# An image-and-text transformer layer on one core: the small operations of its feed-forward norms shared out anew between GpSimd and VectorE

## Chip, cores and metric

The kernel runs on one core of a Trainium2 chip, in one launch. The metric is the device time in microseconds (us); each number of the table below is one execution.

## What is computed

Eight images of 518 x 518 are cut into 1024 patches each and embedded to 192 features; 32 text tokens an image are looked up. The 1056 tokens an image go through one attention block and then through the part that matters here, a feed-forward with quantised activations and weights, 192 to 768 to 192:

```python
def rmsnorm(x, g):
    return x * jax.lax.rsqrt(jnp.mean(x * x, axis=-1, keepdims=True) + EPS) * g

def act_quant(x):
    scale = 127.0 / jnp.clip(jnp.max(jnp.abs(x), axis=-1, keepdims=True), 1e-05, None)
    return jnp.clip(jnp.round(x * scale), -128.0, 127.0) / scale

def bitlinear(x, w, g):
    xn = rmsnorm(x, g)
    xq = xn + jax.lax.stop_gradient(act_quant(xn) - xn)
    wq = w + jax.lax.stop_gradient(weight_quant(w) - w)
    return jnp.einsum('bsd,fd->bsf', xq, wq)
h = jax.nn.gelu(bitlinear(x, w1, g1), approximate=False)
return bitlinear(h, w2, g2)

# the caller
h = h + _L0_ffn_ref(_layernorm(h, axis=-1), w1, g1, w2, g2)
```

Each token thus needs, ahead of each of the two products, one factor that turns it into integers (q) and one that turns the product back (dq). Both come from a mean of squares, a largest absolute value and the mean of the weights' absolute values.

## The kernel before

Each engine runs its own list of instructions, written out by hand, and waits on semaphores. The program has three stages: embedding with the projections (to about 280 us), attention head by head (to about 969 us), and stage C. Stage C has the 66 tiles of 128 tokens in 22 groups of three (CGRP = 3, CG = 22). The function stage_c calls one function an engine for the steps i = -4 to 23: `norms` on GpSimd (POOL), `passes` on ScalarE (ACT), `elementwise` on VectorE (DVE), `products` on TensorE (PE), `stores_and_loads` on the DMA queue (SP). Within a step an engine's order is fixed, and each step works on several groups at once: the hidden layer of group i, the outputs of group i - 1, the tokens' norm of group i + 2, the attention's projection of group i + 3.

The path of one group through the engines, with the lines of the kernel before:

- VectorE: statistics (L1145), mean and variance mvC (L1150), centre (L1157), the largest value peak1 (L1162), the tokens' step m1 (L1169).
- GpSimd: from the variance floor1 (L775), var1 (L777), sd1 (L779), root1 (L780) and fac1 (L782); from m1 the inverse q1 (L788) and dq1 (L790).
- ScalarE: the tokens as integers (L904, three in a row, waiting for q1), their transposes copied (L911), gelu (L880, scaled by dq1), the square with its sum (L888), the hidden layer's transposes copied (L896).
- TensorE: transposes (L1556), up (L1570), transposes of the hidden layer (L1584), down (L1594, L1596); beside them the attention's projection (L1534, L1542) and the spreading of the softmax sums (L1523).
- VectorE on the hidden layer: the largest square (L1177), the step m2 (L1184), the scaling by q2 (L1193), the output with dq2 (L1200). Between these stand the attention's last steps (L1120, L1131, L1136).
- GpSimd on the hidden layer: floor2 (L796), ms2 (L798), q2 (L801), fac2 (L805), root2 (L807), both2 (L809), dq2 (L811).

GpSimd's small operations all have 128 partitions and 3 elements, one for each tile of the group. `ALU.pow` with a tile of 0.5, -0.5 or -1 gives root, inverse root and inverse. An instruction that needs what the one before it on the same engine wrote waits on a semaphore for it. In the names of trace and order the digit is left out (q, m, dq, floor, fac, root, both stand for both norms); "shared" is the large region in which most tiles lie.

Of the waits two matter: `dve.wait_ge(norm_step, g * 5 + 3)` ahead of m1 needs floor1, var1 and sd1, and GpSimd's list begins stage C with a wait for the integer form of w1 (`pool.wait_ge(weights_step, W1_STEPS)`), since fac1 is scaled by wscale. VectorE makes wscale and winv (L1271, L1272) from the weights' sums well ahead of stage C, and the integer weights (L1093 to L1095) just ahead of the first m1.

## Time and profile before

| what | value |
|---|---|
| median of 3 runs | 1285.13 us (1284.32 to 1292.07) |
| profiled execution | 1284.64 us, its span 1282.8 us |
| PE busy | 1141.0 us, 89% |
| DVE busy | 981.7 us, 77% |
| ACT busy | 788.9 us, 61% |
| POOL busy | 386.3 us, 30% |

Busy shares are averages over three stages with different limits. The profile page also has the span in 40 slices of 32 us; stage C is the last ten or so. Start times are in us from the start of the span.

### The profile page before, as it was taken

What the parts mean: (1) busy time and instruction counts of PE and PEld (TensorE: products, weight loads), DVE (VectorE), ACT (ScalarE), POOL (GpSimd) and SP (SyncE); (2) the same over time, 40 slices, a digit from 0 to 9 for tenths busy, and PEclk for the clock granted to TensorE, in tenths of its full rate; (3) what the DMA queues carried; (4) which work ended last, traced back from release to release, by engine and by line L of the source; (5) the groups of instructions that cost most, each with busy time, mean ns of one, the idle gap of its engine ahead of it and who ended that gap; (6) DMA issues with size and microseconds to landing.
All of it is one profiled execution on the core that took longest, in us unless ns stands there. A gap on an engine that the chain in (4) does not pass through costs nothing.

```text
span 1282.8 us, 39330 instructions
## 1 busy us (share of the span) xinstructions
PE 1141.0 (89%) x15183; PEld 759.5 (59%) x15183; DVE 981.7 (77%) x2176; ACT 788.9 (61%) x1595; POOL 386.3 (30%) x1056
## 2 busy tenths in 40 slices
PE   6869999989999999999999999999988777767775
PEld 6658888845555555555555555555545555555554
DVE  2435555469989998899888999898947887887874
ACT  0211221215887888878888888888746766765774
POOL 5000010011121211211212122111105777775673
PEclk8979999968999999999999999999987988887978
DMA  9357777721403224132141321413201021210100
GB/s 277 68 150 215 214 222 207 209 78 36 88 23 73 61 44 87 30 69 65 41 82 34 72 66 35 83 39 101 60 10 38 26 77 44 69 59 14 49 29 28
DMA packets 84719, 104.94 MB, mean 82 GB/s; under 512 B 18200, under 2 KB 72633, under 8 KB 82587
## 3 DMA queue, kind: packets, MB, share of 16 engines
q1 hardware_dynamic: 84450, 102.39, 31.3%
q8 instruction: 115, 1.88, 0.6%
q14 instruction: 58, 0.48, 0.1%
q0 software_dynamic: 96, 0.20, 0.0%
HBM read 64.03 MB, written 37.81 MB: 79 GB/s over the span
## 4 chain that ended last, share of the span: by engine, by line
PE 64%; DVE 13%; POOL 11%; issue 4%; ACT 4%; DMA 2%; SPq 1%; POOLq 0%; DVEq 0%; ACTq 0%
PE psum L1498 20%; PE psum L1469 12%; PE psum L1304 9%; DVE blocks L1088 4%; PE psum L1336 4%; PE psum L1475 3%; PE psum L1430 3%; DVE textmax L1077 2%; PE psum L1407 2%; POOL dq L811 2%; POOL sd L779 2%; PE psum L1342 2%; PE psum L1413 2%; POOL root L780 1%; PE psum L1410 1%
## 5 line engine op out<-in xcount | busy, mean ns | idle before, releaser
L942 ACT ACTIVATE shared<-psum 128x512 f32<-128x512 f32 x960 | 505.5, 583 | 137.4 <-PE psum L1475 112.3
L1088 DVE TENSOR_REDUCE blocks<-psum 128x4 f32<-128x512 f32 (+1 forms) x768 | 422.9, 615 | 51.6 <-PE psum L1430 51.6
L1469 PE MATMUL psum<-qs,ks 51*128 51x512 bf16 (+7 forms) x1728 | 327.9, 280 | 9.6
L1498 PE MATMUL psum<-shared,vs 128*9 128x160 f32 (+8 forms) x6144 | 283.7, 295 | 0.0
L1430 PE MATMUL psum<-ks,qs 51*128 51x512 bf16 (+1 forms) x960 | 223.2, 324 | 6.4 <-DVE textmax L1077 6.1
L1475 PE MATMUL psum<-below,halves 64*128 64x64 bf16 (+3 forms) x1920 | 206.8, 195 | 0.0
L1469 PEld LDWEIGHTS psum<-qs,ks 51*128 51x128 bf16 x1728 | 128.5, 94 | 129.7 <-ACT shared L942 78.5
L1498 PEld LDWEIGHTS psum<-shared,vs 128*9 128x9 f32 x6144 | 131.1, 90 | 73.3 <-issue 49.8
L1475 PEld LDWEIGHTS psum<-below,halves 64*128 64x128 bf16 x1920 | 149.4, 95 | 26.0 <-issue 0.6
L1304 PE MATMUL psum<-shared 128*128 128x192 f32 x768 | 137.1, 337 | 22.7 <-DMA shared<-in_xT 19.3
L742 POOL COPY nmsort<-nmax 128x4 f32<-128x4 f32 x96 | 17.9, 186 | 448.3 <-DVE nmax L1067 447.8
L1304 PEld LDWEIGHTS psum<-shared 128*128 128x128 f32 x768 | 130.5, 198 | 23.3 <-issue 23.3
L1082 DVE TENSOR_REDUCE blocks<-psum 128x4 f32<-128x512 f32 x192 | 131.9, 687 | 2.1 <-PE psum L1413 2.0
L994 DVE TENSOR_TENSOR shared<-psum,shared 128x192 f32<-128x192 f32 x64 | 22.6, 356 | 110.6 <-PE psum L1304 110.1
L1177 DVE CUSTOM_DVE_ANT_0 shared<-shared,g2sq 128x768 f32<-128x768 f32 x66 | 61.3, 952 | 40.4 <-ACT shared L888 40.3
L1430 PEld LDWEIGHTS psum<-ks,qs 51*128 51x128 bf16 x960 | 76.3, 94 | 21.8 <-DVE textmax L1077 11.7
L880 ACT ACTIVATE shared<-psum,dq 128x768 f32<-128x768 f32 x66 | 59.4, 900 | 35.8 <-PE psum L1570 35.1
L837 ACT COPY shared<-psum 96x512 f32<-96x512 f32 (+1 forms) x34 | 17.7, 570 | 96.5 <-PE psum L1327 96.5
L1584 PE MATMUL psum<-identf,shared 128*128 128x128 f32 x396 | 67.2, 316 | 11.0 <-ACT shared L896 9.7
L1407 PE MATMUL psum<-ks,qs 51*128 51x128 bf16 x768 | 75.3, 219 | 1.1 <-ACT shared L844 1.0
L1410 PE MATMUL psum<-above,halves 64*128 64x512 bf16 x192 | 74.4, 388 | 0.0
L1193 DVE SCALAR_TENSOR_TENSOR shared<-shared,q,g2b 128x768 f32<-128x768 f32 x66 | 66.5, 1010 | 1.7 <-PE psum L1584 1.0
(158 smaller groups left out, 1834.3 us busy)
## 6 DMA issues: line engine op xcount, KB each, us to landing
shared<-in_xT SPq DMA_DIRECT2D x15, 1536.0 KB, 8.6
context<-av SPq DMA_DIRECT2D x96, 118.1 KB, 1.9
qs<-q_parts SPq DMA_DIRECT2D x96, 99.0 KB
ks<-k_parts SPq DMA_DIRECT2D x96, 99.0 KB
embedded<-shared SPq DMA_DIRECT2D x16, 384.0 KB, 9.1
shared<-embedded SPq DMA_DIRECT2D x8, 768.0 KB, 5.1
q_parts<-shared SPq DMA_DIRECT2D x16, 288.0 KB, 2.7
k_parts<-shared SPq DMA_DIRECT2D x16, 288.0 KB, 3.6
```

The lines of the kernel that those rows point to most:

```text
L942: nc.scalar.activation(w32[:, n * BANK:n * BANK + CHUNK_W[n]], s2P[(seq * NS2 + n) % RING3][:, 0:CHUNK_W[n]], ACT.Exp).then_inc(exp_done, 1)
L1082: nc.vector.tensor_reduce(ends, by_block.rearrange("p (i e) k -> p i e k", e=2), AX_X, ALU.max, negate=True).then_inc(s1_read, 1)
L1088: nc.vector.tensor_reduce(blocks[:, x, at:at + many], by_block[:, 0:many], AX_X, ALU.max, negate=True).then_inc(s1_read, 1)
L1193: nc.vector.scalar_tensor_tensor(out=wC[:, n % RING2], in0=gl[:, g % RING2, k], scalar=q2[:, g, k:k + 1], in1=g2b[:], op0=ALU.mult, op1=AL ...
L1304: last = mm(convP[t % RING2], xt[:, half, k, t * P:t * P + P], convw[:, k, :], start=k == 0, stop=k == KT - 1)
L1407: mm(place[:, P * i:P * i + P], q[:, P * t:P * t + P], kk[:, P * t:P * t + P], start=i == 0, stop=True, skip_group_check=True)
L1410: mm(place, halves[half:half + HALF, 1:3].rearrange("p a c -> p (a c)"), above[half:half + HALF], start=False, stop=True, skip_group_check ...
L1430: last = mm(place[:, at:at + hi - lo], q[:, P * t:P * t + P], kk[:, lo:hi], start=True, stop=True, skip_group_check=True)
L1469: last = mm(place[:, at:at + w], kk[:, keys], q[:, P * j + a:P * j + a + w], start=True, stop=True, skip_group_check=True)
L1475: last = mm(place[:, at:at + wide], halves[half:half + HALF, rows[0]:rows[1]].rearrange("p a c -> p (a c)"), below[half:half + HALF, first ...
L1498: last = mm(place, value, mine, start=j == (NT if c == 0 else NT - 1), stop=True, skip_group_check=True)
L1584: last = nc.tensor.transpose(x2TP[:, f // 3, f % 3 * P:f % 3 * P + P], wC[:, n % RING2, f * P:f * P + P], identf[:])
```

## The change

The norms' small operations are computed by other formulas, and some on another engine.

- Tokens' norm, GpSimd: floor1, sd1 and fac1 remain, fac1 now being floor1 to the power -0.5, so var1, root1 and the scaling by wscale go. q1 and dq1 go to VectorE, right behind m1: a reciprocal and one scalar_tensor_tensor with the new per-program factor wroot. m1 now waits for all three steps.
- Hidden norm, GpSimd: floor2, ms2, q2 and dq2 remain, dq2 now being both2 to the power 0.5. fac2 and root2 go. VectorE gets inv2 (a reciprocal of ms2) and both2 behind m2, and m2 waits for ms2 too.
- Order on GpSimd: in each step the hidden group's four operations stand ahead of the tokens' norm two groups on. The wait for the integer weights ahead of the first group goes.
- VectorE makes the two columns of wroot behind winv. One memset (a tile of -1) goes from GpSimd's start.

ScalarE, TensorE and the DMA queue keep their instructions. The core of the diff:

```diff
-W1_STEPS = FOLD_STEPS + 2 + 3
+W1_STEPS = FOLD_STEPS + 4 + 3
...
             def norms_of_tokens(g):
-                var = mvC[:, g * CGRP:g * CGRP + CGRP, 1]
                 pool.wait_ge(aggrC_done, g * CGRP + CGRP)
                 own_wait(pool)
-                nc.gpsimd.tensor_scalar(floor1[:, g], var, LN_RMS * FLOOR, LN_REST * FLOOR, ALU.mult, ALU.add
-                                        ).then_inc(norm_step, 1)
-                nc.gpsimd.tensor_scalar(var1[:, g], var, LN_RMS, LN_REST, ALU.mult, ALU.add).then_inc(norm_step, 1)
-                pool.wait_ge(norm_step, g * 5 + 2)
+                nc.gpsimd.tensor_scalar(floor1[:, g], mvC[:, g * CGRP:g * CGRP + CGRP, 1], LN_RMS * FLOOR, LN_REST * FLOOR,
+                                        ALU.mult, ALU.add).then_inc(norm_step, 1)
+                pool.wait_ge(norm_step, g * 3 + 1)
                 nc.gpsimd.tensor_tensor(sd1[:, g], floor1[:, g], halfpos[:], ALU.pow).then_inc(norm_step, 1)
-                nc.gpsimd.tensor_tensor(root1[:, g], var1[:, g], halfneg[:, 0:CGRP], ALU.pow).then_inc(norm_step, 1)
-                pool.wait_ge(norm_step, g * 5 + 4)
-                nc.gpsimd.tensor_scalar(fac1[:, g], root1[:, g], wscale[:, 0:1], None, ALU.mult).then_inc(norm_step, 1)
-
-            def scales_of_tokens(g):
-
-                pool.wait_ge(m1_done, g + 1)
-                own_wait(pool)
-                nc.gpsimd.tensor_tensor(q1[:, g], m1[:, g], lessone[:], ALU.pow).then_inc(q1_ready, 1)
-                pool.wait_ge(norm_step, g * 5 + 5)
-                nc.gpsimd.tensor_tensor(dq1[:, g], m1[:, g], fac1[:, g], ALU.mult).then_inc(dq1_ready, 1)
+                nc.gpsimd.tensor_tensor(fac1[:, g], floor1[:, g], halfneg[:, 0:CGRP], ALU.pow).then_inc(norm_step, 1)
...
+            def factors_of_hidden(g):
+
                 pool.wait_ge(m2_done, g + 1)
                 own_wait(pool)
                 nc.gpsimd.tensor_tensor(q2[:, g], m2[:, g], halfneg[:, 0:CGRP], ALU.pow).then_inc(q2_ready, 1)
-
-            def factors_of_hidden(g):
-                pool.wait_ge(ms_step, g * 2 + 2)
-                nc.gpsimd.tensor_tensor(fac2[:, g], ms2[:, g], halfneg[:, 0:CGRP], ALU.pow).then_inc(dq2_step, 1)
...
+                pool.wait_ge(both2_done, g + 1)
+                nc.gpsimd.tensor_tensor(dq2[:, g], both2[:, g], halfpos[:], ALU.pow).then_inc(dq2_ready, 1)
 
             def norms(i):
-                if is_group(i + 1, 1):
-                    scales_of_tokens(i + 1)
                 if is_group(i):
                     squares_of_hidden(i)
+                    factors_of_hidden(i)
                 if is_group(i + 2, 1):
                     norms_of_tokens(i + 2)
-                if is_group(i):
-                    factors_of_hidden(i)
-
-            pool.wait_ge(weights_step, W1_STEPS)
+
             norms_of_tokens(0)
-            scales_of_tokens(0)
             stage_c(norms)
...
             def step_of_tokens(g):
 
                 dve.wait_ge(peak1_done, g + 1)
-                dve.wait_ge(norm_step, g * 5 + 3)
+                dve.wait_ge(norm_step, g * 3 + 3)
                 nc.vector.scalar_tensor_tensor(out=m1[:, g], in0=peak1[:, g], scalar=1.0 / 127.0, in1=sd1[:, g], op0=ALU.mult,
                                                op1=ALU.max).then_inc(m1_done, 1)
+                dve.wait_ge(m1_done, g + 1)
+                nc.vector.reciprocal(q1[:, g], m1[:, g]).then_inc(q1_ready, 1)
+                nc.vector.scalar_tensor_tensor(out=dq1[:, g], in0=m1[:, g], scalar=wroot[:, 0:1], in1=fac1[:, g], op0=ALU.mult,
+                                               op1=ALU.mult).then_inc(dq1_ready, 1)
...
             def step_of_hidden(g):
 
                 dve.wait_ge(peak2_done, g * CGRP + CGRP)
-                dve.wait_ge(ms_step, g * 2 + 1)
+                dve.wait_ge(ms_step, g * 2 + 2)
                 nc.vector.scalar_tensor_tensor(out=m2[:, g], in0=peaksq[:, g * CGRP:g * CGRP + CGRP], scalar=1.0 / 127.0 ** 2,
                                                in1=floor2[:, g], op0=ALU.mult, op1=ALU.max).then_inc(m2_done, 1)
+                nc.vector.reciprocal(inv2[:, g], ms2[:, g]).then_inc(inv2_done, 1)
+                dve.wait_ge(m2_done, g + 1)
+                dve.wait_ge(inv2_done, g + 1)
+                nc.vector.scalar_tensor_tensor(out=both2[:, g], in0=m2[:, g], scalar=wroot[:, 1:2], in1=inv2[:, g], op0=ALU.mult,
+                                               op1=ALU.mult).then_inc(both2_done, 1)
...
             def output(n):
                 g, k = divmod(n, CGRP)
-                dve.wait_ge(dq2_step, g * 4 + 4)
+                dve.wait_ge(dq2_ready, g + 1)
...
+            link(nc.vector.tensor_scalar(wroot[:, 0:1], wscale[:, 0:1], FLOOR ** 0.5, None, ALU.mult))
+            link(nc.vector.tensor_tensor(wroot[:, 1:2], wscale[:, 1:2], wscale[:, 1:2], ALU.mult))
```

GpSimd before, in the middle of stage C. Twelve of the fourteen instructions of a step, from the hidden group's first to the next step's tokens' scales:

```order
L796 TENSOR_SCALAR floor<-sumsq 128x3 [waits squared]
L798 TENSOR_SCALAR ms<-sumsq 128x3
L801 TENSOR_TENSOR q<-m,halfneg 128x3 [waits m2_done]
L775 TENSOR_SCALAR floor<-mvC 128x3 [waits aggrC_done]
L777 TENSOR_SCALAR var<-mvC 128x3
L779 TENSOR_TENSOR sd<-floor,halfpos 128x3 [waits norm_step]
L780 TENSOR_TENSOR root<-var,halfneg 128x3
L782 TENSOR_SCALAR fac<-root,wscale 128x3 [waits norm_step]
L805 TENSOR_TENSOR fac<-ms,halfneg 128x3 [waits ms_step]
L807 TENSOR_TENSOR root<-m,q 128x3 [waits q2_ready]
L809 TENSOR_TENSOR both<-root,fac 128x3 [waits dq2_step]
L811 TENSOR_SCALAR dq<-both,wscale 128x3 [waits dq2_step]
```

The two that are not shown follow, the tokens' scales q (L788) and dq (L790). GpSimd now, the whole step:

```order
L784 TENSOR_SCALAR floor<-sumsq 128x3 [waits squared]
L786 TENSOR_SCALAR ms<-sumsq 128x3
L792 TENSOR_TENSOR q<-m,halfneg 128x3 [waits m2_done]
L794 TENSOR_TENSOR dq<-both,halfpos 128x3 [waits both2_done]
L774 TENSOR_SCALAR floor<-mvC 128x3 [waits aggrC_done]
L777 TENSOR_TENSOR sd<-floor,halfpos 128x3 [waits norm_step]
L778 TENSOR_TENSOR fac<-floor,halfneg 128x3
```

The step has half as many instructions, dq2 stands ahead of the tokens' norm, and nothing of GpSimd waits for m1 any more. VectorE before, from the hidden step m2 to the tokens' step m1 and one further:

```order
L1184 SCALAR_TENSOR_TENSOR m<-peaksq,floor 128x3 [waits ms_step,peak2_done]
L1157 SCALAR_TENSOR_TENSOR shared<-shared,mvC,g1b 128x192 [waits aggrC_done,shifted]
L1145 BN_STATS bnC<-shared 128x6 [waits aggrC_done,h2_ready]
L1200 SCALAR_TENSOR_TENSOR shared<-psum,dq,shared 128x192 [waits down_done,dq2_step]
L1157 SCALAR_TENSOR_TENSOR shared<-shared,mvC,g1b 128x192 [waits aggrC_done,shifted] x2
L1193 SCALAR_TENSOR_TENSOR shared<-shared,q,g2b 128x768 [waits x2T_done,gelu_done,q2_ready]
L1200 SCALAR_TENSOR_TENSOR shared<-psum,dq,shared 128x192 [waits down_done,dq2_step]
L1193 SCALAR_TENSOR_TENSOR shared<-shared,q,g2b 128x768 [waits x2T_done,gelu_done,q2_ready]
L1131 TENSOR_TENSOR shared<-psum,shared 128x192 [waits proj_done]
L1162 TENSOR_REDUCE peak<-shared 128x3 [waits centred]
L1145 BN_STATS bnC<-shared 128x6 [waits aggrC_done,h2_ready]
L1169 SCALAR_TENSOR_TENSOR m<-peak,sd 128x3 [waits norm_step,peak1_done]
```

VectorE now, the start of the same piece, with inv2 and both2:

```order
L1166 SCALAR_TENSOR_TENSOR m<-peaksq,floor 128x3 [waits ms_step,peak2_done]
L1168 RECIPROCAL inv<-ms 128x3
L1171 SCALAR_TENSOR_TENSOR both<-m,wroot,inv 128x3 [waits inv2_done,m2_done]
L1135 SCALAR_TENSOR_TENSOR shared<-shared,mvC,g1b 128x192 [waits aggrC_done,shifted]
L1123 BN_STATS bnC<-shared 128x6 [waits aggrC_done,h2_ready]
```

and its end, with q1 and dq1 ahead of the third scaling of the hidden layer:

```order
L1123 BN_STATS bnC<-shared 128x6 [waits aggrC_done,h2_ready]
L1147 SCALAR_TENSOR_TENSOR m<-peak,sd 128x3 [waits norm_step,peak1_done]
L1150 RECIPROCAL q<-m 128x3 [waits m1_done]
L1151 SCALAR_TENSOR_TENSOR dq<-m,wroot,fac 128x3
L1180 SCALAR_TENSOR_TENSOR shared<-shared,q,g2b 128x768 [waits x2T_done,gelu_done,q2_ready]
```

Between these two pieces VectorE's order is as before.

## Rows read from the trace of the kernel before

**Rows 1.** Page, part 2: busy tenths of GpSimd in 40 equal slices of the span.

```profile
POOL 5000010011121211211212122111105777775673
```

**Rows 2.** Sums of two stretches: length, busy us and instructions by engine, granted clock, DMA.

```profile
980.01:1202.78 222.77, 169.05 (x1062) 124.28 (x1061) 184.81 (x463) 147.79 (x256) 157.83 (x224) 0.87 0.16 48
1202.78:1256.60 53.82, 38.75 (x236) 29.44 (x235) 39.21 (x96) 36.91 (x65) 39.66 (x57) 0.78 0.07 23
```

**Rows 3.** Chain of waits, 1099 to 1113 us: start, us on the chain, what.

```profile
1102.93 0.88 POOL q L801
...
1104.69 1.50 POOL sd L779
...
1108.06 0.89 POOL fac L805
...
1109.55 2.04 POOL dq L811
1111.59 0.85 POOL q L788
```

**Rows 4.** Who waited for whom, VectorE, 980.01 to 1202.78: us in total, times, longest.

```profile
DVE shared L1177 <- ACT shared L888: 27.9, 14, 2.5
DVE shared L1200 <- PE psum L1596: 4.0, 8, 1.5
```

**Rows 5.** ScalarE in order of time, at 1112 us: start, us; in brackets idle before.

```profile
1112.47 1.14 ACT L904 ACTIVATE shared<-shared,q 128x192 f16<-128x192 f32 x3 [2.74 <-POOL q L788]
```

**Rows 6.** VectorE in order of time, the pass that begins at 1102.58.

```profile
1102.58 0.17 DVE L1184 SCALAR_TENSOR_TENSOR m<-peaksq,floor 128x3 f32<-128x3 f32 x1
...
1104.47 1.01 DVE L1193 SCALAR_TENSOR_TENSOR shared<-shared,q,g2b 128x768 f32<-128x768 f32 x1
...
1105.93 1.01 DVE L1193 SCALAR_TENSOR_TENSOR shared<-shared,q,g2b 128x768 f32<-128x768 f32 x1
...
1108.05 0.14 DVE L1169 SCALAR_TENSOR_TENSOR m<-peak,sd 128x3 f32<-128x3 f32 x1
...
1108.11 1.01 DVE L1193 SCALAR_TENSOR_TENSOR shared<-shared,q,g2b 128x768 f32<-128x768 f32 x1
...
1109.67 0.95 DVE L1177 CUSTOM_DVE_ANT_0 shared<-shared,g2sq 128x768 f32<-128x768 f32 x1
...
1115.17 0.96 DVE L1177 CUSTOM_DVE_ANT_0 shared<-shared,g2sq 128x768 f32<-128x768 f32 x1 [1.99 <-ACT shared L888]
...
1116.30 0.17 DVE L1184 SCALAR_TENSOR_TENSOR m<-peaksq,floor 128x3 f32<-128x3 f32 x1
```

**Rows 7.** VectorE in order of time, at 933 us.

```profile
933.07 0.17 DVE L1272 RECIPROCAL winv<-wscale 128x2 f32<-128x2 f32 x1
934.46 0.45 DVE L1120 TENSOR_TENSOR cxn<-shared,psum 108x288 f32<-108x288 f32 x1 [1.22 <-PE psum L1523]
```

**Rows 8.** VectorE in order of time, at 957 us: two instructions, the second needing the first.

```profile
957.26 1.01 DVE L1093 TENSOR_SCALAR w1f<-w1f,winv 96x1536 f32<-96x1536 f32 x1
958.30 0.95 DVE L1094 TENSOR_SCALAR w1f<-w1f 96x1536 f32<-96x1536 f32 x1
```

**Rows 9.** GpSimd in order of time, the last group.

```profile
1265.83 0.86 POOL L796 TENSOR_SCALAR floor<-sumsq 128x3 f32<-128x3 f32 x1 [6.24 <-ACT shared L888]
1266.77 0.19 POOL L798 TENSOR_SCALAR ms<-sumsq 128x3 f32<-128x3 f32 x1
```

**Rows 10.** Who waited for whom, ScalarE, 1202.78 to 1256.6.

```profile
ACT shared L904 <- POOL q L788: 9.8, 4, 2.7
```

**Rows 11.** VectorE in order of time, at 962 us.

```profile
962.02 0.16 DVE L1169 SCALAR_TENSOR_TENSOR m<-peak,sd 128x3 f32<-128x3 f32 x1 [1.78 <-POOL sd L779]
```

**Rows 12.** VectorE in order of time, the pass that begins at 1191.18.

```profile
1191.18 0.16 DVE L1184 SCALAR_TENSOR_TENSOR m<-peaksq,floor 128x3 f32<-128x3 f32 x1
...
1201.65 0.96 DVE L1177 CUSTOM_DVE_ANT_0 shared<-shared,g2sq 128x768 f32<-128x768 f32 x1 [0.58 <-ACT shared L888]
```

**Rows 13.** VectorE by line, 980 to 1202.8: busy us, mean ns, idle before.

```profile
L1108 DVE RECIPROCAL rsums<-sums 96x1152 f32<-96x1152 f32 x1 | 7.3, 7318 | 0.0
```

More of the change, by code:

```diff
@@ L236, in early_fusion_kernel @@
         halfpos = sb("halfpos", [P, CGRP])
-        lessone = sb("lessone", [P, CGRP])
         idx_sb = sb("idx_sb", [P, TXT_TILES], I32)
@@ L256, in early_fusion_kernel @@
         winv = sb("winv", [P, 2])
+        wroot = sb("wroot", [P, 2])
         shared = sb("shared", [P, SHARED])
@@ L331, in early_fusion_kernel @@
         sumsq, peaksq = sb("sumsq", [P, CT]), sb("peaksq", [P, CT])
-        var1, floor1, sd1, root1, fac1, peak1, m1, q1, dq1 = (sb(name, [P, CG, CGRP]) for name in (
-            "var1", "floor1", "sd1", "root1", "fac1", "peak1", "m1", "q1", "dq1"))
-        ms2, floor2, fac2, m2, q2, root2, both2, dq2 = (sb(name, [P, CG, CGRP]) for name in (
-            "ms2", "floor2", "fac2", "m2", "q2", "root2", "both2", "dq2"))
+        floor1, sd1, fac1, peak1, m1, q1, dq1 = (sb(name, [P, CG, CGRP]) for name in (
+            "floor1", "sd1", "fac1", "peak1", "m1", "q1", "dq1"))
+        ms2, inv2, floor2, m2, q2, both2, dq2 = (sb(name, [P, CG, CGRP]) for name in (
+            "ms2", "inv2", "floor2", "m2", "q2", "both2", "dq2"))
         idx_loaded, gathered = sem("idx_loaded"), sem("gathered")
@@ L383, in early_fusion_kernel @@
         squared, peak2_done, ms_step, m2_done = sem("squared"), sem("peak2_done"), sem("ms_step"), sem("m2_done")
-        q2_ready, dq2_step, w_ready = sem("q2_ready"), sem("dq2_step"), sem("w_ready")
+        q2_ready, dq2_ready, w_ready = sem("q2_ready"), sem("dq2_ready"), sem("w_ready")
+        inv2_done, both2_done = sem("inv2_done"), sem("both2_done")
         x2T_done, x2T_copied, down_done, out_done = sem("x2T_done"), sem("x2T_copied"), sem("down_done"), sem("out_done")
@@ L700, in _ @@
             nc.gpsimd.memset(halfpos[:], 0.5).then_inc(const_late, 1)
-            nc.gpsimd.memset(lessone[:], -1.0).then_inc(const_late, 1)
             nc.gpsimd.memset(qs[:].rearrange("p k m t -> p (k m t)").bitcast(F32), 0.0).then_inc(rows_filled, 1)
@@ L721, in _ @@
             nc.gpsimd.tensor_tensor(g2sq[:], g2b[:], g2b[:], ALU.mult).then_inc(squares_of_g2, 1)
-            pool.wait_ge(const_late, 4)
+            pool.wait_ge(const_late, 3)
             def three_parts(step, whole, rest, parts):
@@ L801, in squares_of_hidden @@
                 nc.gpsimd.tensor_tensor(q2[:, g], m2[:, g], halfneg[:, 0:CGRP], ALU.pow).then_inc(q2_ready, 1)
-            def factors_of_hidden(g):
-                pool.wait_ge(ms_step, g * 2 + 2)
-                nc.gpsimd.tensor_tensor(fac2[:, g], ms2[:, g], halfneg[:, 0:CGRP], ALU.pow).then_inc(dq2_step, 1)
-                pool.wait_ge(q2_ready, g + 1)
-                nc.gpsimd.tensor_tensor(root2[:, g], m2[:, g], q2[:, g], ALU.mult).then_inc(dq2_step, 1)
-                pool.wait_ge(dq2_step, g * 4 + 2)
-                nc.gpsimd.tensor_tensor(both2[:, g], root2[:, g], fac2[:, g], ALU.mult).then_inc(dq2_step, 1)
-                pool.wait_ge(dq2_step, g * 4 + 3)
-                nc.gpsimd.tensor_scalar(dq2[:, g], both2[:, g], wscale[:, 1:2], None, ALU.mult).then_inc(dq2_step, 1)
+                pool.wait_ge(both2_done, g + 1)
+                nc.gpsimd.tensor_tensor(dq2[:, g], both2[:, g], halfpos[:], ALU.pow).then_inc(dq2_ready, 1)
             def norms(i):
-                if is_group(i + 1, 1):
-                    scales_of_tokens(i + 1)
                 if is_group(i):
                     squares_of_hidden(i)
+                    factors_of_hidden(i)
                 if is_group(i + 2, 1):
                     norms_of_tokens(i + 2)
-                if is_group(i):
-                    factors_of_hidden(i)
-            pool.wait_ge(weights_step, W1_STEPS)
             norms_of_tokens(0)
-            scales_of_tokens(0)
             stage_c(norms)
```

## Prediction

> **What bounds the kernel now.** I read the page first, then the stage that the change touches, then one pass of it, engine by engine.
>
> The page has GpSimd nearly idle for most of the program and at five to seven tenths in the last ten slices [rows 1]. So the change can matter only in the last quarter, the feed-forward stage, whose steady part runs from 980 to 1257 us. The sums of two stretches [rows 2] show no engine full there: over 16 passes (one is the distance from one m L1184 to the next) and 222.8 us VectorE is busy 184.8, GpSimd 157.8 with 224 instructions, 14 a pass, ScalarE 147.8. When nobody is full, a ring of waits sets the time, and the chain of waits shows it [rows 3]: after m L1184 on VectorE comes GpSimd alone, from 1102.93 to 1112.44: the hidden group's q, the norms of tokens two groups on, the hidden group's factors, at last q L788, on which the next L904 waits. That is 9.5 us of a pass of 13.7 (m at 1102.58, the next at 1116.30 [rows 6]). Both neighbours pay: VectorE waits 27.9 us in 14 waits for the square that follows L904 [rows 4], and ScalarE waits 2.74 us at one L904 [rows 5].
>
> Inside the pass of 1102.58 to 1116.30, VectorE's only gap is the 1.99 us ahead of L1177 at 1115.17 [rows 6]. Its own work is thus 13.72 - 1.99 = 11.7 us. It is the next bound, and close.
>
> **The change, part by part.**
>
> *The ring through GpSimd is cut.* q1 and dq1 move to VectorE right behind m L1169, which stands at 1108.05 [rows 6]; q L788 ended at 1112.44. q1 would be there by about 1108.6, near 3.8 us sooner, and L904 can start as soon as ScalarE is free, 2.74 us sooner [rows 5]. The wait of 27.9 us has no reason left once the ring is shorter than VectorE's own work: I credit all of it. VectorE also waits 4.0 us at output L1200 for a product of TensorE, 1.5 of it at once [rows 4]; the short ones follow the pause in which TensorE too waits for L904. I credit 2.5 and leave 1.5. Sum: -30.4 us.
>
> *Four small operations come onto VectorE* (q1, dq1, inv2, both2), which is now the bound, so they count in full. The trace has no reciprocal of 128x3. The nearest is that of 128x2, 0.17 us [rows 7]. The two scalar_tensor_tensors are like L1169 and L1184: the next instruction starts 0.06 after L1169 (1108.05, 1108.11) [rows 6], so a small operation in a row costs about 0.1. One that needs its predecessor's result starts 0.03 after the predecessor's end (1.01 from 957.26, next 958.30) [rows 8]: some 0.2. There are two of each kind: 2 x 0.1 + 2 x 0.2 = 0.6 a pass, bounded by 0.3 (all overlapped) and 4 x 0.2 = 0.8. For 16 passes: +9.6.
>
> *VectorE's m1 now waits for all three norm steps*, and those stand behind the hidden group's two powers on GpSimd. Behind this wait on VectorE are q1, dq1, the third hidden scaling L1193 and everything after; L904 waits for it too. From the end of m2 (1102.75) to m1 (1108.05) is 5.3, with 0.3 for the new small operations 5.6 us. GpSimd must do in that time: q2 (starts 0.18 later, 0.88), dq2, floor1, sd1, fac1. A power is 0.89 undisturbed and 1.50 beside a long L1193; a tensor_scalar is 0.19 or 0.86 [rows 3, 9]. All short: 0.18 + 0.88 + 4 gaps of 0.08 + 0.89 + 0.19 + 2 x 0.89 = 4.2, no wait. dq2 at 0.9, floor1 at 0.86 and both last powers at 1.50: 6.1, hence 0.5 of waiting. Which holds turns on whether sd1 gets in ahead of the second L1193 (1105.93), which starts 0.45 after the end of the first [rows 6], about when sd1 would. I take the middle, 0.3 a pass: +4.8, with 0 and 0.6 as bounds.
>
> Here a rule can be weighed. The power at 1104.69 began inside L1193 (1104.47 to 1105.48) and took 1.50; that at 1108.06 began 0.05 ahead of an L1193 and took 0.89 [rows 3, 6]. The Trainium skill (SBUF — State Buffer, section "SBUF: two separate sides") has GpSimd and a VectorE instruction with two SBUF inputs contend for an exclusive pair of ports, where whoever starts first keeps it and the other fully blocks. For GpSimd as the loser the rows agree. For VectorE they don't: L1193 at 1108.11 took 1.01, as the others did. By the rows the sum has no such term; by the rule the pass would be longer by up to a power, which is the third rival.
>
> *Passes from 1202.78 to 1256.60.* VectorE has less to do there (39.2 busy in 53.8 us [rows 2]), and ScalarE's waits for q, 9.8 us in 4 [rows 10], are what goes. In the first of these passes VectorE's own work is still the longer by about 0.6. The wait for fac1 is hidden here by ScalarE's own work. Sum: -9.2.
>
> *The entry.* The first group's norms no longer wait for the integer weights. VectorE stood 1.78 us at its first m1 for sd [rows 11], with the projections that TensorE needs queued behind it. That goes, and q1 and dq1 cost 0.4 there: -1.4. The two wroot operations stand at 933.2, in front of a gap of over 1 us (winv ends at 933.24, the next starts at 934.46 [rows 7]): nothing while that gap lasts, 0.3 without it.
>
> *The end.* In the last group m2 waits for ms2 as well as floor2, 0.28 us more (1266.69 to 1266.96) [rows 9], and the scalings wait for q2 behind it: +0.3. dq2, one power after q2 in place of four operations, is done before its output is due, as it was.
>
> Everything else removed from GpSimd (var1, root1 and its scaling, fac2, root2, both2, dq1) is already in the cut of the ring and brings nothing more. In total -30.4 + 9.6 + 4.8 - 9.2 - 1.4 + 0.3 = -26.3 us. The profiled execution took 1284.64 (span 1282.8), 0.5 below the median. 1284.6 - 26.3 = **1258 us**.
>
> **The pass that tests this already.** Once in the old kernel VectorE came late for another reason and the ring had slack: from 1191.18 to 1202.78 the pass took 11.60 us with 0.58 of waiting [rows 12]. So the other engines can follow a pass of 11.0 to 11.6. The forecast asks less of them: 222.8 - 30.4 + 14.4 = 206.8 us for 16 passes, and without the 7.3 us reciprocal of the last sums [rows 13], which only one has, 12.5 a pass.
>
> **Rivals.**
>
> *1. The small operations are cheaper and the powers slip in.* 0.3 a pass for the four and no wait at m1: 9.6 less, 1248. For it: L1193 follows L1169 after 0.06 us [rows 6]. Against: two of them need a result just written.
>
> *2. A wait takes the place of the old one on VectorE.* Its outputs L1200 wait for the down product, TensorE's down product waits for the output before, and at a shorter pass this pair has less slack. The price by the longest seen is 1.5, by the mean 0.5 a wait [rows 4]; at 0.7 in each of 16 passes +11: 1269. Against it is the pass at 1191.
>
> *3. The rule of the ports.* A power in front of a VectorE operation with two inputs holds it up. Taken as one such meeting a pass, for 0.7 of the 0.89 us of a power, +11: 1269. Against it is the L1193 at 1108.11. The rule is that of the page cited above.
>
> *4. Slower: GpSimd's new order makes fac1 late in every pass.* If dq2 takes 2.04, as dq L811 did at 1109.55, and the other powers 1.7, m1 waits 1.06 + 2.12 + 0.95 + 2 x 1.76 - 5.6 = 2.1 us. The first part then changes by -30.4 + 9.6 + 16 x 2.1 = +12.8. In the later passes the delay passes ScalarE's own work and eats 5 of the 9.2. With entry and end: +7.5, 1292. It ends above the old time once the wait is over about 1.6 us a pass. For it: the 2.04 is in the trace. Against: that operation met two L1177 in a row, and dq2 now stands where only short operations of VectorE are.
>
> *5. The change does not reach the ring*, another wait having been as long all along: 1284. The 2.74 and 27.9 us both end at GpSimd's q, so hardly.
>
> **How the numbers follow.** Forecast 0.66, with its own range of 1251 to 1265 (small operations 0.4 to 0.8 a pass, m1's wait 0 to 0.6). Rival 1 0.16, rival 2 0.11, rival 3 0.03, rival 4 0.03, rival 5 0.01. The range of 1247 to 1268 takes in rival 1 and what of rival 2 costs up to 0.6 a pass. What a measurement of this kernel can tell from no change is about 1%, 13 us: faster by more 0.94, within 0.04, slower 0.02.
>
> **What the new profile would show.** Right: no wait of L904 for GpSimd; the waits of L1177's line for the square below 5 us in total over the 16 passes; a pass of 11.8 to 12.6 us; 7 instructions a pass on GpSimd; VectorE over nine tenths busy in the stage. m1's line shows waits for GpSimd's fac between 0 and 0.6 us each. The first m1 has no wait. Wrong: waits at m1 over 1 us (rival 4), at output for TensorE over 0.5 in most passes (rival 2), L1193's line with a mean well over 1.01 us (rival 3). What would make the whole wrong is a ring that I have not seen, of ScalarE and TensorE, longer than 12 us; the rows on either give no sign of one.

## The result, and the profile after

The changed kernel takes **1244.66 us** (median of 4 runs, 1244.09 to 1250.4), the kernel before 1285.59 in the same comparison: a ratio of 0.9677, with an interval of 0.964 to 0.9715. The forecast was 1258 with a range of 1247 to 1268. The direction, the cut of the ring and the new bound came out as forecast, but the gain is 41 us and not 26, and the time lies just below the range: most of the difference lies in two terms of the sum, VectorE's own work and its wait at m1. The profiled execution took 1244.4 us with a span of 1242.6, which is 40.2 shorter than before.

First GpSimd's slices on the page, to be read against [rows 1]. Ahead of them stands VectorE's row of the same table.

```profile
DVE  2435555549998988999889898898994899999995
...
POOL 5001000111122122121221212212110334433451
```

GpSimd has gone from five to seven tenths to three to five in the last slices, and VectorE stands mostly at nine. On the page's chain of the work that ended last, VectorE's share is now 23% and GpSimd's 1%, where they were 13% and 11%.

The sums of the same two stretches follow, from the first m (now L1166) to the 17th and from there to the 21st, as in [rows 2]. The columns are length, then busy us and instructions of PE, PEld, DVE, ACT and POOL, then clock and DMA.

```profile
979.69:1174.39 194.70, 145.44 (x1061) 106.30 (x1060) 188.85 (x527) 148.95 (x256) 78.85 (x112) 0.96 0.19 55
1174.39:1216.79 42.40, 32.30 (x244) 22.61 (x242) 40.37 (x113) 36.64 (x64) 22.02 (x28) 1.00 0.09 29
```

The 16 passes fell from 222.77 to 194.70 us, and in them VectorE is busy 188.85, or 0.97 of the time. Its idle time fell from 222.77 - 184.81 = 37.96 us to 5.85. GpSimd has 112 instructions, 7 a pass, and half its former work. The granted clock of TensorE rose from 0.87 to 0.96, and from 0.78 to 1.00 in the second stretch; TensorE pauses less there, and VectorE hardly waits for it, as the next list shows.

All that VectorE waited for in the first of these stretches (in total, times, longest), against [rows 4]:

```profile
DVE cxn L1098 <- PE psum L1512: 1.4, 1, 1.4
DVE shared L1109 <- PE psum L1523: 1.1, 1, 1.1
DVE m L1147 <- POOL fac L778: 0.4, 1, 0.4
```

The waits for the square (27.9 us) and at the output (4.0 us) are both gone altogether. The two waits of 1.4 and 1.1 belong to the last attention sums and were there before. The third is the wait that the change adds: it shows once in 16 passes. ScalarE had waited for q in each of the 16 passes, and 9.8 us more in the four later ones [rows 10]. Its line for the 16 passes of the kernel before:

```profile
ACT shared L904 <- POOL q L788: 38.6, 16, 3.0
```

Its waits in both stretches now hold none for q:

```profile
ACT shared L858 <- PE psum L1559: 37.8, 43, 2.9
ACT shared L889 <- PE psum L1545: 10.9, 1, 10.9
ACT shared L874 <- PE psum L1573: 0.4, 1, 0.4
```

One pass of VectorE in order of time, from one m L1166 to the next, to be laid beside [rows 6] (start, us, what):

```profile
1083.87 0.16 DVE L1166 SCALAR_TENSOR_TENSOR m<-peaksq,floor 128x3 f32<-128x3 f32 x1
1083.95 0.17 DVE L1168 RECIPROCAL inv<-ms 128x3 f32<-128x3 f32 x1
1084.23 0.22 DVE L1171 SCALAR_TENSOR_TENSOR both<-m,wroot,inv 128x3 f32<-128x3 f32 x1
1084.37 0.41 DVE L1135 SCALAR_TENSOR_TENSOR shared<-shared,mvC,g1b 128x192 f32<-128x192 f32 x1
1084.70 0.35 DVE L1123 BATCH_NORM_STATS2 bnC<-shared 128x6 f32<-128x192 f32 x1
1084.97 0.40 DVE L1187 SCALAR_TENSOR_TENSOR shared<-psum,dq,shared 128x192 f32<-128x192 f32 x1
...
1085.94 1.01 DVE L1180 SCALAR_TENSOR_TENSOR shared<-shared,q,g2b 128x768 f32<-128x768 f32 x1
1086.87 0.41 DVE L1187 SCALAR_TENSOR_TENSOR shared<-psum,dq,shared 128x192 f32<-128x192 f32 x1
1087.20 1.00 DVE L1180 SCALAR_TENSOR_TENSOR shared<-shared,q,g2b 128x768 f32<-128x768 f32 x1
...
1089.32 0.14 DVE L1147 SCALAR_TENSOR_TENSOR m<-peak,sd 128x3 f32<-128x3 f32 x1
1089.49 0.18 DVE L1150 RECIPROCAL q<-m 128x3 f32<-128x3 f32 x1
1089.58 0.19 DVE L1151 SCALAR_TENSOR_TENSOR dq<-m,wroot,fac 128x3 f32<-128x3 f32 x1
1089.69 1.01 DVE L1180 SCALAR_TENSOR_TENSOR shared<-shared,q,g2b 128x768 f32<-128x768 f32 x1
...
1094.59 0.17 DVE L1128 BATCH_NORM_AGGREGATE mvC<-bnC 128x2 f32<-128x6 f32 x1
1094.68 0.93 DVE L1159 CUSTOM_DVE_ANT_0 shared<-shared,g2sq 128x768 f32<-128x768 f32 x1
...
1095.64 0.16 DVE L1166 SCALAR_TENSOR_TENSOR m<-peaksq,floor 128x3 f32<-128x3 f32 x1
```

The pass takes 11.77 us and no row between has a wait in brackets. From m L1166 to the centre L1135 it is 0.50 us, where it was 0.11 (the centre then stood at 1102.69), and from m L1147 to the scaling 0.37, where it was 0.06: at their own places the four small operations cost 0.39 + 0.31 = 0.7 us a pass. But other steps got shorter. These are the rows of the kernel before around the same first output, which stood in the gap that [rows 6] leaves out:

```profile
1103.03 0.35 DVE L1145 BATCH_NORM_STATS2 bnC<-shared 128x6 f32<-128x192 f32 x1
1103.48 0.42 DVE L1200 SCALAR_TENSOR_TENSOR shared<-psum,dq,shared 128x192 f32<-128x192 f32 x1
...
1105.60 0.42 DVE L1200 SCALAR_TENSOR_TENSOR shared<-psum,dq,shared 128x192 f32<-128x192 f32 x1
```

From the statistics to the output it was 0.45 us and is 0.27; from the first scaling (1104.47) to the next output it was 1.13 and is 0.93. Before, both outputs began after the end of the instruction ahead of them, by 0.10 us (1103.38 to 1103.48) and 0.12 us (1105.48 to 1105.60), gaps too short to stand among the waits; now both begin before that end, by 0.08 us each. The last square shows the same: at 1094.68 it begins 0.08 us before its neighbour's end, where the one of 1115.17 [rows 6] began after a wait.

GpSimd in order of time, one step of the kernel after:

```profile
1095.99 0.85 POOL L792 TENSOR_TENSOR q<-m,halfneg 128x3 f32<-128x3 f32 x1 [2.01 <-DVE m L1166]
1096.81 0.85 POOL L794 TENSOR_TENSOR dq<-both,halfpos 128x3 f32<-128x3 f32 x1
1097.74 1.04 POOL L774 TENSOR_SCALAR floor<-mvC 128x3 f32<-128x3 f32 x1
1098.87 0.85 POOL L777 TENSOR_TENSOR sd<-floor,halfpos 128x3 f32<-128x3 f32 x1
1099.68 1.00 POOL L778 TENSOR_TENSOR fac<-floor,halfneg 128x3 f32<-128x3 f32 x1
1105.29 0.20 POOL L784 TENSOR_SCALAR floor<-sumsq 128x3 f32<-128x3 f32 x1 [4.61 <-ACT shared L866]
1105.57 0.19 POOL L786 TENSOR_SCALAR ms<-sumsq 128x3 f32<-128x3 f32 x1
```

sd, at 1098.87, began 0.10 us ahead of VectorE's second scaling (1098.97), so it took 0.85 and not the 1.50 that the forecast had weighed; over the 16 passes its mean is 0.89. fac ended at 1100.68, 0.4 us ahead of the m that needs it (1101.09).

### The profile page after: what moved, and what is told of

It reads as the page before. It is cut to its first block, busy times and chain, and to the rows that moved or that the text cites. A ratio compares the mean times of both kernels' runs of the same rounds, so it can differ in the third digit from the quotient of the medians.

```text
span 1242.6 us, 39265 instructions
## 1 busy us (share of the span) xinstructions
PE 1111.7 (89%) x15183; PEld 735.9 (59%) x15183; DVE 988.5 (80%) x2266; ACT 789.3 (64%) x1595; POOL 282.8 (23%) x901
## 4 chain that ended last, share of the span: by engine, by line
PE 65%; DVE 23%; issue 6%; DMA 2%; SPq 2%; ACT 1%; POOL 1%; DVEq 0%; ACTq 0%; POOLq 0%
PE psum L1487 21%; PE psum L1458 12%; PE psum L1293 9%; PE psum L1325 4%; DVE blocks L1066 4%; PE psum L1464 3%; PE psum L1419 3%; DVE shared L1159 3%; DVE textmax L1055 3%; DVE shared L1180 2%; PE psum L1396 2%; PE psum L1331 2%; PE psum L1402 2%; DVE shared L1187 1%; PE psum L1399 1%
## 5 line engine op out<-in xcount | busy, mean ns | idle before, releaser
L1419 PEld LDWEIGHTS psum<-ks,qs 51*128 51x128 bf16 x960 | 76.3, 94 | 21.8 <-DVE textmax L1055 11.7
L1180 DVE SCALAR_TENSOR_TENSOR shared<-shared,q,g2b 128x768 f32<-128x768 f32 x66 | 66.5, 1011 | 1.1 <-POOL q L792 0.7
L1325 PE MATMUL psum<-shared,wqkv 97*96 97x512 f32 (+3 forms) x136 | 65.0, 624 | 2.3 <-ACT shared L815 2.3
L1573 PE MATMUL psum<-identf,shared 128*128 128x128 f32 x396 | 58.5, 286 | 7.2 <-ACT shared L874 4.7
```

What stands on the lines that cost most here:

```text
L1180: nc.vector.scalar_tensor_tensor(out=wC[:, n % RING2], in0=gl[:, g % RING2, k], scalar=q2[:, g, k:k + 1], in1=g2b[:], op0=ALU.mult, op1=AL ...
L1325: last = mm(qkP[which][:, 0:cols], wqkv[0:DH + a, a, which, :], zT[0:DH + a, a, 0:cols], start=a == 0, stop=a == 1)
L1419: last = mm(place[:, at:at + hi - lo], q[:, P * t:P * t + P], kk[:, lo:hi], start=True, stop=True, skip_group_check=True)
```

## The experiments

Of a profile, "passes" below are the 16 from the first m of the hidden layer, then the four after them, in us; "entry" is the time from the reciprocal of the last sums at about 926 us to that first m (before 54.33, after 52.79).

**1. GpSimd's order.** The changed kernel with its queue put back in the old order, where factors_of_hidden now holds dq2 alone and q2 is in scales_of_hidden.

```diff
                 if is_group(i):
                     squares_of_hidden(i)
-                    factors_of_hidden(i)
+                    scales_of_hidden(i)
                 if is_group(i + 2, 1):
                     norms_of_tokens(i + 2)
+                if is_group(i):
+                    factors_of_hidden(i)
```

> The changed kernel, with GpSimd's order as it was: the hidden group's q2, then the tokens' norm of two groups on, then dq2. Nothing else differs. Theory A (the new order is worth nothing by itself, since dq2 is needed only in the next pass and the tokens' norm now has half a microsecond to spare): the time of the changed kernel, 1244 to 1246 us, and fac1 about 0.9 us earlier in each pass. Theory B (the order is part of the gain: with dq2 late, VectorE's outputs wait for it): a wait of VectorE's output line for GpSimd's dq of over 0.5 us a pass and 1255 us or more.

It took 1246.11 us (ratio to before 0.9713, 0.9691 to 0.9735); passes 194.45 and 42.42 against 194.70 and 42.40. So the new order is worth nothing that can be measured once q1 stands on VectorE.

**2. q1 and dq1 alone.** The kernel before, with these two on VectorE behind m1.

```diff
-                if is_group(i + 1, 1):
-                    scales_of_tokens(i + 1)
...
+                dve.wait_ge(m1_done, g + 1)
+                nc.vector.reciprocal(q1[:, g], m1[:, g]).then_inc(q1_ready, 1)
+                dve.wait_ge(norm_step, g * 5 + 5)
+                nc.vector.tensor_tensor(dq1[:, g], m1[:, g], fac1[:, g], ALU.mult).then_inc(dq1_ready, 1)
```

> The kernel before, with q1 and dq1 alone moved to VectorE behind m1; GpSimd keeps its formulas, its order and 12 of its 14 small operations a pass, and the first group still waits for the integer weights. Theory A (the gain is the cut of the ring, not the smaller amount of GpSimd's work): nearly the whole gain, 1243 to 1252 us, the difference to the changed kernel being 1.5 us at the entry less two small operations on VectorE, with perhaps a wait of dq1 for the last of GpSimd's norm steps. Theory B (the amount of GpSimd's work counts, by its length or by disturbing VectorE): about half the gain, 1262 to 1268 us, or more.

1243.69 us, ratio 0.9692 (0.9662 to 0.9722): the whole gain, with 12 of GpSimd's 14 operations a pass left there. So it comes from the cut of the ring and not from the smaller amount of GpSimd's work. Its passes are even shorter than those of the changed kernel, 188.78 and 39.98, since VectorE has two small operations less. Its entry is longer, 56.49. VectorE in order of time, in this kernel, shows most of why:

```profile
963.37 0.16 DVE L1158 SCALAR_TENSOR_TENSOR m<-peak,sd 128x3 f32<-128x3 f32 x1 [1.78 <-POOL sd L779]
963.57 0.18 DVE L1161 RECIPROCAL q<-m 128x3 f32<-128x3 f32 x1
964.51 0.16 DVE L1163 TENSOR_TENSOR dq<-m,fac 128x3 f32<-128x3 f32 x1 [0.76 <-POOL fac L782]
```

The first group's norm still waits for the integer weights, m1 for the norm (the 1.78 of [rows 11]), and now dq1 too, 0.76 more. That is 2.5 of the 3.7 us between the two entries; in the rows behind, VectorE also waits longer for TensorE's projections (1.16 and 1.70 us, against 0.75 and 0.79 in the changed kernel). In the changed kernel the same m1 shows no wait:

```profile
961.51 0.16 DVE L1147 SCALAR_TENSOR_TENSOR m<-peak,sd 128x3 f32<-128x3 f32 x1
961.71 0.17 DVE L1150 RECIPROCAL q<-m 128x3 f32<-128x3 f32 x1
```

**3. The small operations twice.** The changed kernel with a copy of each of the four on VectorE.

```diff
+                nc.vector.reciprocal(q1x[:, g], m1[:, g]).then_inc(extra, 1)
+                nc.vector.scalar_tensor_tensor(out=dq1x[:, g], in0=m1[:, g], scalar=wroot[:, 0:1], in1=fac1[:, g], op0=ALU.mult,
+                                               op1=ALU.mult).then_inc(extra, 1)
...
+                nc.vector.reciprocal(inv2x[:, g], ms2[:, g]).then_inc(extra2, 1)
+                nc.vector.scalar_tensor_tensor(out=both2x[:, g], in0=m2[:, g], scalar=wroot[:, 1:2], in1=inv2x[:, g], op0=ALU.mult,
+                                               op1=ALU.mult).then_inc(extra2, 1)
```

> The changed kernel, with each of the four small operations on VectorE done twice, the extra ones into tiles that nobody reads and with the same waits. Theory A (they cost 0.7 us a pass where they stand, and the net 0.25 a pass seen against the kernel before is because short waits of under 0.2 us, which the view of waits doesn't list, went at the same time): VectorE's passes grow by 0.6 to 0.8 us, and the time by 12 to 16 us, to 1257 to 1261. Theory B (four such operations cost 0.25 us a pass): 5 us more, 1249 to 1251.

1257.1 us, ratio 0.9792 (0.9759 to 0.9825); passes 205.28, or +10.6: 0.66 us a pass for four, against the 0.6 of the forecast. What the operations cost where VectorE is full was sized right.

**4. q1 and dq1 back on GpSimd.** The changed kernel with these two behind the tokens' norm there, dq1 in two operations; m1 waits for sd1 and no longer for fac1.

```diff
                     norms_of_tokens(i + 2)
+                    scales_of_tokens(i + 2)
...
-                nc.vector.reciprocal(q1[:, g], m1[:, g]).then_inc(q1_ready, 1)
-                nc.vector.scalar_tensor_tensor(out=dq1[:, g], in0=m1[:, g], scalar=wroot[:, 0:1], in1=fac1[:, g], op0=ALU.mult,
-                                               op1=ALU.mult).then_inc(dq1_ready, 1)
```

> The changed kernel, with q1 and dq1 back on GpSimd behind the tokens' norm of the same step (dq1 in two operations), so that the ring through GpSimd is closed again but with the short list: m2, q2, dq2, floor1, sd1, fac1, m1, q1. Theory A (a ring costs only where it is longer than VectorE's own work; this one is about 10.8 us a pass against 11.2): the time of the changed kernel or up to 6 us less, 1238 to 1246, since VectorE has two operations fewer. Theory B (any ring through GpSimd costs a good part of the gain): a wait of ScalarE's integers for GpSimd's q in most passes and 1252 us or more.

1248.52 us, ratio 0.9725 (0.9708 to 0.9741); passes 194.27 and 45.71. Nearly every one of the 16 passes takes 11.4 to 11.6 us, and the later four take 11.4 on average, where the changed kernel needs 10.6. Short waits stand all along the ring again, ScalarE's for q and VectorE's for GpSimd's ms (in the 16 passes):

```profile
ACT shared L897 <- POOL q L803: 5.3, 15, 0.4
DVE m L1177 <- POOL ms L789: 3.8, 11, 0.3
```

So with q1 on GpSimd the ring is still there, of some 11.5 us: just the length of VectorE's own work where that is fullest, and longer where it is less.

**5. All four on GpSimd.** The shorter formula of the tokens' norm kept, and inv2 and both2 taken back too, into factors_of_hidden; scales_of_tokens computes q1 and dq1.

```diff
                 if is_group(i):
                     squares_of_hidden(i)
-                    factors_of_hidden(i)
+                    scales_of_hidden(i)
                 if is_group(i + 2, 1):
                     norms_of_tokens(i + 2)
+                    scales_of_tokens(i + 2)
+                if is_group(i):
+                    factors_of_hidden(i)
```

> The changed kernel's shorter formula for the tokens' norm (fac1 from floor1), with all four small operations back on GpSimd: the order there is squares, q2, the tokens' norm of two groups on, that group's q1 and dq1, the hidden factors. Nothing is added on VectorE. It tells what the cut of GpSimd's work gives without VectorE's help. Theory A: the ring m2, q2, floor1, sd1, fac1, q1 is then about 11 us, as in the kernel that took q1 back (11.5 a pass), and GpSimd's own sum of 13 instructions stays below it: 1244 to 1252. Theory B: with q1 on GpSimd behind four powers the old ring of 13.5 us a pass is there again: 1275 to 1285.

1250.25 us, ratio 0.9713 (0.9662 to 0.9764). Much of the gain can thus be had without one more operation on VectorE; q1 stands ahead of the hidden factors there, and behind a tokens' norm with two operations less, so the ring is shortened and not cut. Which of the two does it no run separates: the old kernel with q1 put ahead of the hidden factors, and nothing else changed, was not run. Most of the passes take 11.8 us, and a new wait stands in them, for the hidden factor at the output. The sums of the 16 passes (columns as above), and VectorE's longest wait in them:

```profile
977.05:1174.37 197.32, 146.13 (x1061) 107.34 (x1060) 181.03 (x462) 147.67 (x256) 129.29 (x209) 0.96 0.18 54
```

```profile
DVE shared L1203 <- POOL dq L815: 12.7, 15, 1.2
```

This run also shows where most of the rest of the gain came from. VectorE's instructions are those of the kernel before (462 records against 463), but they are busy 181.03 us here and 184.81 there [rows 2]. The instructions are no shorter, their own durations adding up to 215.6 us here and 215.4 there. What differs is how much neighbours overlap. Counting of each row only what lies behind the end of the one before it, the 48 squares take 41.5 us here and 43.2 there, where 14 of them came after a wait. The outputs take 17.0 there, 16.3 here, where 15 still wait for dq, and 14.9 in the changed kernel, where none waits.

**6. inv2 and both2 back on GpSimd.** q1 and dq1 stay on VectorE, and the entry is that of the changed kernel.

```diff
+                nc.gpsimd.tensor_tensor(inv2[:, g], ms2[:, g], halfneg[:, 0:CGRP], ALU.pow).then_inc(dq2_step, 1)
+                nc.gpsimd.tensor_tensor(root2[:, g], m2[:, g], q2[:, g], ALU.mult).then_inc(dq2_step, 1)
+                nc.gpsimd.tensor_tensor(both2[:, g], root2[:, g], inv2[:, g], ALU.mult).then_inc(dq2_step, 1)
+                nc.gpsimd.tensor_scalar(dq2[:, g], both2[:, g], wscale[:, 1:2], None, ALU.mult).then_inc(dq2_ready, 1)
...
-                nc.vector.reciprocal(inv2[:, g], ms2[:, g]).then_inc(inv2_done, 1)
-                nc.vector.scalar_tensor_tensor(out=both2[:, g], in0=m2[:, g], scalar=wroot[:, 1:2], in1=inv2[:, g], op0=ALU.mult,
-                                               op1=ALU.mult).then_inc(both2_done, 1)
```

> The changed kernel, but with inv2 and both2 of the hidden group's factors taken back to GpSimd, behind the tokens' norm and in the old form of four operations; q1 and dq1 stay on VectorE, and m2 waits for floor2 alone. Theory A: VectorE's own work is the whole bound, so a small pair taken off it is worth 0.37 us a pass: 20 passes give -7.5, and the entry stays that of the changed kernel (52.8 us from the first reciprocal of the last sums to the first m2, where the kernel with q1 and dq1 alone moved needed 56.5): 1237 to 1240 us. Theory B: the kernel with q1 and dq1 alone moved had a short steady part because its later start let other engines run ahead; then nothing comes from the pair and this kernel stays at 1244 to 1246.

**1235.16 us**, ratio 0.9586 (0.9547 to 0.9624), below the changed kernel's. Passes 189.13 and 40.15, entry 52.49: the steady part of experiment 2 with the entry of the changed kernel. In this kernel m2 no longer waits for ms2. The pair is worth (194.70 + 42.40 - 189.13 - 40.15) / 20 = 0.39 us a pass, the 0.39 that the rows show between m L1166 and the centre.

**7 and 8. What a late fac1 costs.** The changed kernel with one power more ahead of fac1 on GpSimd, and with three (the loop over 3).

```diff
+                for n in range(1):
+                    nc.gpsimd.tensor_tensor(spare[n][:, g], floor1[:, g], halfneg[:, 0:CGRP], ALU.pow).then_inc(spent, 1)
                 nc.gpsimd.tensor_tensor(fac1[:, g], floor1[:, g], halfneg[:, 0:CGRP], ALU.pow).then_inc(norm_step, 1)
```

> The changed kernel with one more power of 128x3 on GpSimd, into a tile that nobody reads, between sd1 and fac1. It measures what the wait of m1 for fac1 costs, which the forecast charged with 0.3 us a pass. Theory A: fac1 is ready some 0.4 us ahead of m1, so a power of 0.9 makes m1 wait 0.5 a pass and VectorE, which is full, pays it in each of 20 passes: +10, 1254 to 1256. Theory B: GpSimd's slack is a whole power or more (its own work is far from full): no wait, 1244 to 1246.

> As the kernel with one power more, with three of them. Theory A: 2.7 us more on GpSimd, 0.4 of it hidden: 2.3 a pass in 20 passes and some 2 at the entry, +48, about 1293: this is the slower side that the forecast named, and its slope against the kernel with one power more is a power's 0.9 us each a pass. Theory B: VectorE has slack of another kind that takes up part of such a wait, as the old kernel's short waits did: less than half of that, 1265 or below.

They took 1256.31 (ratio 0.9741, 0.9687 to 0.9795) and 1297.39 us (1.0063, 1.0032 to 1.0094). VectorE's wait at m1 in 16 passes, first with one, then with three:

```profile
DVE m L1151 <- POOL fac L782: 7.9, 16, 1.3
```

```profile
DVE m L1151 <- POOL fac L782: 32.4, 16, 2.9
```

One power of 0.9 us gives 0.5 of waiting a pass, so some 0.4 of it was slack. The 16 passes grew by 10.1 us, of which 7.5 is the added wait and 1.9 added busy time (190.72 against 188.85) with the same 527 instructions. With three powers the wait is 2.0 a pass and the kernel is 0.6% slower than the one before: the slower rival is real where fac1 comes that late, and the changed kernel is 0.4 us on the safe side of a regular wait there.

**9. q1 alone on VectorE.** Experiment 6 with dq1 back on GpSimd too, as two operations at the end of the step; m1 waits for sd1 alone.

```diff
+                if is_group(i + 2, 1):
+                    scales_of_tokens(i + 2)
...
-                nc.vector.scalar_tensor_tensor(out=dq1[:, g], in0=m1[:, g], scalar=wroot[:, 0:1], in1=fac1[:, g], op0=ALU.mult,
-                                               op1=ALU.mult).then_inc(dq1_ready, 1)
```

> The kernel with the hidden pair back on GpSimd (1235.2 us, 229.3 us for its 20 passes), and with dq1 back there too, last in the step: of the four small operations only q1 is left on VectorE, and m1 waits for sd1 alone. Theory A: VectorE's work is still the bound, and a small operation taken off it is worth 0.15 to 0.35 us a pass as long as no ring is as long as a pass of 11: 3 to 7 us less in the 20 passes, 1228 to 1232. Theory B: that kernel has reached the length of the ring through q2, q1 and TensorE, or dq1, now last of GpSimd's step behind the wait for m1, holds up the next squares: the 20 passes take 229 to 235 us and the time is 1235 to 1241.

1234.7 us, ratio 0.9597 (0.9566 to 0.9627): not to be told from experiment 6 by its time. The profile has 186.77 and 40.03 for the passes, 2.5 less than there, which is 0.12 us a pass for one small operation, just short of the 3 that the first theory gives, and with 226.8 us for the 20 passes below the 229 of the second. The medians, 0.5 us apart, cannot tell so little. Whether moving dq1 back pays is left open.

## Why the forecast was off

The span fell by 40.2 us where the terms gave 26.3. Term by term, from the sums and waits above:

| Term | forecast | measured |
|---|---|---|
| VectorE's waits (all its idle time), 16 passes | -30.4 | -32.5 |
| small operations, 16 passes (VectorE's busy time) | +9.6 | +4.0 |
| m1's wait for fac1 | +4.8 | +0.4 |
| the four later passes | -9.2 | -11.4 |
| entry | -1.4 | -1.5 |
| end | +0.3 | -0.4 |
| ahead of the entry (the reciprocal at 925.68 came at 926.90) | 0 | +1.2 |
| sum | -26.3 | -40.2 |

(VectorE's idle time fell by 37.96 - 5.85 = 32.1; with the 0.4 at m1 set apart, 32.5. Its busy time rose by 188.85 - 184.81 = 4.0.) Of the 13.9 us between the sums, 5.6 lie in VectorE's own work, 4.4 in m1's wait, 2.2 in the later passes and 2.1 in the waits that go; the small terms make -0.4.

**Right.** The ring through GpSimd was the bound, and its cut through q1 alone gives the gain (experiment 2). A shortened ring gives nearly as much (experiments 4 and 5), so the cut is sufficient but not the only way. VectorE became the bound, at 0.97. No wait for q is left at ScalarE, the waits for the square are gone, the first m1 has no wait, GpSimd has 7 instructions a pass. The price of the four operations where VectorE is full holds, 0.66 by doubling.

The pass was to take 11.8 to 12.6 us and takes 11.4 to 11.8 in most of the 16; the reasons follow.

**Wrong, the wait of m1 for fac1.** It was charged with the middle of 0 to 0.6 us a pass, and the measured value is at the lower end: 0.4 us in 16 passes. The step that failed is the choice of the middle. The forecast had named what decides it, whether sd1 gets in ahead of the second scaling, and called it about even. Its own slow terms give an answer: m2's 0.17, the 0.18 up to q2, 0.88, 0.90 for dq2, 0.86 for floor1 and three gaps of 0.08 put sd1 3.23 us behind the start of m2, and the second scaling stood 3.35 behind it in the old pass (1102.58 to 1105.93), before anything was added. In the step shown it is 3.23 (1095.64 to 1098.87) and 3.33. With sd1 at 0.89 the slow case of 6.1 becomes 5.5, inside the 5.6 allowed, so no wait was to be charged even there. Experiment 7 puts the slack at 0.4 us. This is 4.4 of the 13.9 us.

**Wrong, VectorE's own work.** The forecast took the busy time and the gaps between rows of the waiting kernel as VectorE's own work, and added 0.6 a pass to it. In the pass from 1102.58 its 11.7 us hold 0.4 of gaps too short for the list of waits, as VectorE is busy for 11.34 us there. Experiment 5 shows that those same instructions are busy for 3.8 us less when the long waits for the square are gone, most of what separates +9.6 from +4.0. The other 1.8 is that the four operations then add 188.85 - 181.03 = 7.8 and not 9.6, and 1.4 of that is overlap at the outputs which experiment 5 still lacked. The forecast had a better figure in hand: the pass from 1191.18 to 1202.78 [rows 12], in which VectorE hardly waited, has 11.60 - 0.58 = 11.0 us, which with 0.6 makes 11.6. It was used only to show that the other engines can follow; the same pass of the changed kernel (1162.98 to 1174.39) takes 11.41. Experiments 7 and 8 show the other direction: 527 instructions are busy 188.85, 190.72 and 191.74 us as the wait at m1 grows. The rows above show such a place, the output 0.45 us behind the statistics before and 0.27 after: 0.10 of it was a short gap, 0.08 is overlap. That TensorE's higher granted clock (0.96 for 0.87) is what brings the output's product earlier would fit, but no run isolates it.

**Too careful, the short waits at the output.** 1.5 of 4.0 us were left standing, and all went. ScalarE's L904 had waited for q in every one of the 16 passes (38.6 us, 16 times), so that pause stood ahead of each of the eight, and nothing in the rows set the last 1.5 apart.

**The later passes.** The forecast took ScalarE's waits for q as what goes. What went is VectorE's idle time, 53.82 - 39.21 = 14.6 us, of which 2.0 are left, against 1.2 of new work: -11.4. There too the full engine's idle time is the better measure, as in the main stretch. That was the term to read from the same column of [rows 2] as the first.

**The rivals.** Rival 1 (cheaper small operations and no wait at m1, 1248) came nearest, with half of it right: the wait is absent, but the operations are not cheaper. That its 4.8 us for them lies close to the measured +4.0 is luck, as the full price is paid and other instructions give part of it back. Rival 2 did not happen; the output has no wait in the list. Rival 3, a scaling held up by a power, is refuted by the mean of the scalings' line in the 16 passes, 1011 ns against 1010 before (busy us, mean ns, idle before):

```profile
L1180 DVE SCALAR_TENSOR_TENSOR shared<-shared,q,g2b 128x768 f32<-128x768 f32 x48 | 48.4, 1011 | 0.0
```

The Trainium skill (SBUF — State Buffer, section "SBUF: two separate sides") has whoever comes second at the shared ports fully blocked. As far as GpSimd is the second the rows agree, with 1.04 us for the tensor_scalar at 1097.74, which otherwise takes 0.19. As far as VectorE would be, the measurement decides against it: the scaling at 1098.97, begun inside the power sd, took 1.01, as every one does:

```profile
1098.97 1.01 DVE L1180 SCALAR_TENSOR_TENSOR shared<-shared,q,g2b 128x768 f32<-128x768 f32 x1
```

Rival 4, the slower side, did not happen here; experiment 8 makes fac1 that late, and with 2.0 us of waiting a pass it gives 1297, where the forecast's 2.1 gave 1292. Rival 5 is refuted by the result itself.

## What to carry to other kernels

When a ring of waits is cut, count what the engine that becomes the bound was idle, all of it, and not only the waits that a list names; its own busy time in the waiting kernel is a slight overstatement of what it needs (here 2%). Then take off it what the engine that was relieved can now carry: moving two of the four small operations was enough to cut the ring, and the other two cost 7.8 us in the 20 passes where they had been put (9.5 by the medians). Where a term hangs on which of two operations starts first, add up both starts from the rows, in the slow case too, before taking the middle.

## What the runs showed of the hardware

- A GpSimd operation that starts inside one of VectorE's scalings ends after it: a tensor_scalar of 128x3 took 1.04 us beside the scaling of 1097.71 to 1098.72, and 0.19 alone; a power took 1.00 and 0.85. The power fac of 1099.68 ended 0.70 us behind the end of the scaling it began in (1099.98 to 1100.68), and sd in [rows 3], begun inside the scaling of 1104.47 to 1105.48, ended 0.71 behind it. The scaling's mean stayed at 1.01 us in every kernel read.
- On VectorE, the pair inv2 and both2 costs 0.39 us a pass, as much as its two rows last (0.17 and 0.22), and a copy of all four operations 0.66, under the 0.76 that their four rows last.
- VectorE's busy time for the same instructions is no constant: 181.0 to 184.8 us for 463 of them, and 188.9 to 191.7 for 527, more where it waits more. Between 184.8 and 181.0 the instructions' own durations are the same (215.4 and 215.6 us in total); what changed is their overlap.
